# Keys and values of both halves projected together ahead of the loop, query pieces cut by column group, and the routing tables and down weights loaded inside the loop

## The diff under test

Keys and values of both halves come from one matmul for each column group, with 2 x 77 columns in place of 77, so a piece holds three column groups of both halves. A piece of queries now holds four column groups with all heads: 16 matmuls of 128 columns in place of 64 of 32. There are 16 pieces ahead of the loop and four in it (the queries of the second half, at steps 0 to 3); the second turning of the rows moves ahead of the loop too. The first scores wait for all query pieces of their half. ScalarE's order ahead of the loop changes with it, and so does that of VectorE. On the DMA queue the key copies of both halves come one after the other; the gate weights, bias and selection table are issued once three score tiles are used, and the down weights in four parts, each after one more attention output tile.

```diff
--- before.py
+++ after.py
@@ -41,8 +41,7 @@
 VC = 2 * HD + 1
 QUAD = 32
 GROUPS = P // QUAD
-PER_BANK = {"q": 4, "k": 6, "v": 6}
-OF_KIND = {"q": NH, "k": C, "v": C}
+PER_BANK = {"q": 4, "k": 3, "v": 3}
...
@@ -53,24 +52,17 @@
-        return [(kind, hf, n * u, min(n, OF_KIND[kind] - n * u), bank) for u, bank in enumerate(banks)]
-
-    k0, k1 = of("k", 0, (0, 1, 2)), of("k", 1, (4, 5, 7))
-    v0, q0 = of("v", 0, (3, 7, 6)), of("q", 0, (2, 4, 5, 6))
-    v1, q1 = of("v", 1, (7,) * 3), of("q", 1, (7,) * 4)
-    first = k0 + k1 + v0[:1] + q0 + v0[1:]
-    return first + q1[:1] + v1[:2] + q1[1:2] + v1[2:] + q1[2:]
+        return [(kind, hf, n * u, min(n, C - n * u), bank) for u, bank in enumerate(banks)]
+
+    k, v = of("k", None, (0, 1, 2, 3, 4, 5)), of("v", None, (7, 3, 6, 4, 5, 7))
+    return k + v[:1] + of("q", 0, (6, 2, 4, 5)) + v[1:] + of("q", 1, (7,) * 4)
 
 
 PIECES = pieces()
 
 
-def last_piece(kind, hf):
+def last_piece(kind, hf=None):
     return max(i for i, x in enumerate(PIECES) if x[:2] == (kind, hf))
-
-
-def queries_of(hf, h):
-    return [x[:3] for x in PIECES].index(("q", hf, h - h % PER_BANK["q"]))
 
 
 def same_bank_before(i):
...
@@ -269,13 +261,13 @@
         def piece_of(i):
             kind, hf, first, n, bank = PIECES[i]
             if kind == "q":
-                src = ps[:, bank, :].rearrange("p (x h) -> p x h", h=n)
-                tmp = high[:, i % RING, :].rearrange("p (x h) -> p x h", h=n)
-                return kind, src, tmp, QF[:, hf].rearrange("p c (x h) -> p (c x) h", h=NH)[:, :, first:first + n]
-            src = ps[:, bank, 0:SKV * n].rearrange("p (r c) -> p r c", c=n)
-            tmp = high[:, i % RING, 0:SKV * n].rearrange("p (r c) -> p r c", c=n)
+                src = ps[:, bank, :].rearrange("p (c x) -> p c x", c=n)
+                tmp = high[:, i % RING, :].rearrange("p (c x) -> p c x", c=n)
+                return kind, src, tmp, QF[:, hf, first:first + n]
+            src = ps[:, bank, 0:HALVES * SKV * n].rearrange("p (f r c) -> p f r c", f=HALVES, c=n)
+            tmp = high[:, i % RING, 0:HALVES * SKV * n].rearrange("p (f r c) -> p f r c", f=HALVES, c=n)
             dst = KF if kind == "k" else VF
-            return kind, src, tmp, dst[:, hf].rearrange("p (r c) -> p r c", c=C)[:, :, first:first + n]
+            return kind, src, tmp, dst[:, :].rearrange("p f (r c) -> p f r c", c=C)[:, :, :, first:first + n]
 
...
         WN, WHIGH = 4, {0: 0, 3: 1, 7: 2, 11: 3}
         WLN, WLOW0 = 8, 1
         LOW_ACT = 3
-        FIRST = last_piece("v", 0) + 1
-        FILL = {0: "x", 1: FIRST, 2: FIRST + 1, 3: FIRST + 2, 4: FIRST + 3, 5: FIRST + 4, 6: "v0", 7: FIRST + 5, 8: "v1",
-                9: FIRST + 6}
+        FIRST = last_piece("v") + 1
+        FILL = {0: FIRST, 1: FIRST + 1, 2: FIRST + 2, 3: FIRST + 3, 4: "v0", 5: "v1"}
 
 
 
...
@@ -313,18 +304,19 @@
             sp.dma_start(cb[:, :], cbf16).then_inc(s_cb, 16)
             sp.dma_start(ch[:, :], cf16).then_inc(s_cb, 16)
 
-            def spread_keys(hf):
-                sp.wait_ge(piece_ready, last_piece("k", hf) + 1)
-                sp.wait_ge(kz_zero, 1)
+            sp.wait_ge(piece_ready, last_piece("k") + 1)
+            sp.wait_ge(kz_zero, 1)
+            for hf in range(HALVES):
                 for g in range(GROUPS):
                     sp.dma_start(KZ[QUAD * g:QUAD * (g + 1), hf, g, :], KF[QUAD * g:QUAD * (g + 1), hf, :]).then_inc(k_quads[hf], 16)
-
-            spread_keys(0)
+            sp.wait_ge(scores_used, 3)
             sp.dma_start(gw[:, :], gwT).then_inc(s_gw, 16)
             sp.dma_start(gb[:, :], gbias.partition_broadcast(P)).then_inc(s_gw, 16)
             sp.dma_start(sel[:, :, :], csel).then_inc(s_gw, 16)
-            sp.dma_start(eds[:, :, :], ed).then_inc(s_ed, 16)
-            spread_keys(1)
+            for k in range(4):
+                a, b = UNITS * k // 4, UNITS * (k + 1) // 4
+                sp.wait_ge(o_ready, k + 1)
+                sp.dma_start(eds[:, a:b], ed[:, a:b]).then_inc(s_ed, 16)
 
             for hf in range(HALVES):
                 sp.wait_ge(o_ready, CHUNKS * (hf + 1))
...
@@ -466,24 +458,27 @@
                 act.wait_ge(y_ready, hf + 1)
                 act.dma_start(token_view(out, hf)[1], rows_of(y, hf, 1)).then_inc(s_out, 16)
 
+            def rows_copied(hf):
+                act.wait_ge(xnT_psum, hf + 1)
+                nc.scalar.copy(xnT[:, hf], ps[:, 6, :]).then_inc(xnT_ready, 1)
+
             magnitudes(0, s_eg)
             act.wait_ge(fac_ready, 1)
-            for i in range(3):
+            for i in range(5):
                 high_half(i)
-            for i in range(3, 6):
-                high_half(i)
-            act.wait_ge(xnT_psum, 1)
-            nc.scalar.copy(xnT[:, 0], ps[:, 6, :]).then_inc(xnT_ready, 1)
-            high_half(6)
-            for i in range(7, 11):
+            rows_copied(0)
+            for i in range(5, 11):
                 high_half(i)
             act.wait_ge(consts_set, 1)
             act.wait_ge(escale_ready, 1)
             exps(0)
-            high_half(11)
-            high_half(12)
+            for i in range(11, 13):
+                high_half(i)
+            exps(1)
+            for i in range(13, FIRST):
+                high_half(i)
+            rows_copied(1)
             magnitudes(1, s_eu)
-            exps(1)
             for t in range(NT):
                 if t + 2 < NT:
                     exps(t + 2)
...
@@ -786,36 +781,31 @@
                 what = FILL.get(at)
                 if isinstance(what, int):
                     low_half(what)
-                elif what == "x":
-                    v.wait_ge(xnT_psum, 2)
-                    nc.vector.tensor_copy(xnT[:, 1], ps[:, MISC, :]).then_inc(xnT_ready, 1)
                 elif what:
                     values_copied(1, int(what[1]))
 
             magnitudes()
             rows = rows_stats()
             peaks(0, 6, 4)
-            some_of(rows, 5)
+            some_of(rows, 2)
             beside(factors(), rows)
             all_of(rows)
             rows_norm(0)
-            for i in range(3):
+            for i in range(6):
                 low_half(i)
             rows_norm(1)
-            for i in range(3, 7):
+            for i in range(6, 11):
                 low_half(i)
             all_of(backward())
-            low_half(7)
-            low_half(8)
             all_of(shift(0))
-            low_half(9)
-            low_half(10)
+            for i in range(11, 13):
+                low_half(i)
             all_of(shift(1))
-            low_half(11)
-            low_half(12)
-            peaks(1, MISC, 2)
+            for i in range(13, FIRST):
+                low_half(i)
             for k in range(2):
                 values_copied(0, k)
+            peaks(1, MISC, 2)
             all_of(shift(2))
             weight_factors()
             stage = post(0)
...
@@ -874,15 +864,15 @@
                 kind, hf, first, n, bank = PIECES[i]
                 if same_bank_before(i) is not None:
                     pe.wait_ge(piece_ready, same_bank_before(i) + 1)
-                for c in range(C) if kind == "q" else range(first, first + n):
+                for c in range(first, first + n):
                     for g in range(GROUPS):
                         o = ps[QUAD * g:QUAD * (g + 1), bank]
                         if kind == "q":
-                            o = o[:, QUAD * c:QUAD * (c + 1)].rearrange("p (x h) -> p x h", h=n)
-                            src = xnT[:, hf].rearrange("p (x n) -> p x n", n=BH)[:, :, NH * g + first:NH * g + first + n]
+                            o = o[:, P * (c - first):P * (c - first + 1)].rearrange("p (x n) -> p x n", n=NH)
+                            src = xnT[:, hf].rearrange("p (x n) -> p x n", n=BH)[:, :, NH * g:NH * (g + 1)]
                         else:
-                            o = o[:, 0:SKV * n].rearrange("p (r c) -> p r c", c=n)[:, :, c - first]
-                            src = ctx_sb[:, hf, SKV * g:SKV * (g + 1)]
+                            o = o[:, 0:HALVES * SKV * n].rearrange("p (f r c) -> p f r c", f=HALVES, c=n)[:, :, :, c - first]
+                            src = ctx_sb[:, :, SKV * g:SKV * (g + 1)]
                         last = mm(o, wpad[:, KIND[kind], c], src, start=True, stop=True)
                 last.then_inc(piece_psum, 1)
 
...
@@ -912,34 +902,26 @@
             def fill(at):
                 what = FILL.get(at)
                 if isinstance(what, int):
-                    if FILL.get(at - 1) == "x":
+                    if what == FIRST:
+                        pe.wait_ge(wfac_ready, 1)
                         pe.wait_ge(xnT_ready, 2)
-                    elif FILL.get(at - 1) == "v0":
-                        pe.wait_ge(v_ready, 3)
-                    elif FILL.get(at - 1) == "v1":
-                        pe.wait_ge(v_ready, 4)
                     project(what)
-                elif what == "x":
-                    pe.wait_ge(wfac_ready, 1)
```

(35 more changed lines are left out.)

## What the kernel has to compute

```python
q = layernorm(x) @ wq.T; k = ctx @ wk.T; v = ctx @ wv.T      # reshaped to (b, 16, s, 8)
scores = einsum('bhqd,bhkd->bhqk', q, k) / sqrt(8)           # key index > query index masked
x = x + reshape(softmax(scores) @ v) @ wproj.T
z = layernorm(x)
topk_idx, topk_w = gate(z, gate_w, gate_bias)                # 2 of 4 groups, 8 of 32 experts, times 2.5
outs = (silu(z @ expert_gate.T) * (z @ expert_up.T)) @ expert_down.T     # for each expert
x = x + sum(topk_w * outs[topk_idx]) + shared_mlp(z)
```

## Baseline

| what | value |
|---|---|
| time, median of 3 runs (lowest to highest) | 203.46 us (203.43 to 204.46) |
| profiled execution: its own time / its span | 204.81 us / 203.0 us |
| busy share of the span: PE / VectorE / ScalarE / GpSimd | 77% / 67% / 47% / 22% |
| mean granted TensorE clock | 0.912 |
| instructions in the span | 6340 |
| float32 projection records on PE (line 886): queries / keys and values | x1024 / x512 |

### Its profile

How to read it: one execution, slowest core, us unless ns; L and a number is a source line. 1 busy time by engine, 2 the same in 40 slices (tenths; PEclk the granted TensorE clock), 3 DMA queues, 4 the chain that set the end, 5 groups by cost and what they waited for, 6 DMA issues and landing times.

```text
span 203.0 us, 6340 instructions
## 1 busy us (share of the span) xinstructions
PE 156.1 (77%) x2714; PEld 120.4 (59%) x2714; DVE 135.9 (67%) x367; ACT 96.2 (47%) x145; POOL 45.4 (22%) x40
## 2 busy tenths in 40 slices
PE   0776326696776775983377799999999999999992
PEld 0665325485776664873266377667666666777661
DVE  0599712499778768489659758777798555666661
ACT  2385113759788887494534522236423332222220
POOL 8100000225978556827340000000000000000000
PEclk9999975769999999699555899999999999999998
DMA  6942570000000001200000120000000200000001
GB/s 180 367 155 54 126 260 6 3 0 3 5 3 3 3 3 55 55 6 0 0 0 3 52 52 3 0 2 5 0 0 0 55 0 0 0 3 2 0 0 52
DMA packets 4956, 7.70 MB, mean 38 GB/s; under 512 B 2912, under 2 KB 3168, under 8 KB 4544
## 3 DMA queue, kind: packets, MB, share of 16 engines
q1 hardware_dynamic: 4336, 6.38, 10.1%
q10 hardware_dynamic: 592, 0.92, 1.9%
HBM read 5.61 MB, written 1.05 MB: 33 GB/s over the span
## 4 chain that ended last, share of the span: by engine, by line
PE 63%; DVE 17%; issue 12%; ACT 4%; DMA 2%; ACTq 0%
PE ps L1092 15%; PE ps L886 12%; PE ps L1070 7%; PE ps L1068 7%; PE ps L1069 7%; DVE mx L573 4%; PE ps L1081 3%; PE ps L945 2%; DMA wat<-wattn 2%; PE ps L961 2%; PE ps L946 2%; DVE Sm L574 2%; PE ps L976 1%; PE ps L1001 1%; DVE VF L746 1%
## 5 line engine op out<-in xcount | busy, mean ns | idle before, releaser
L509 ACT ACTIVATE sg<-ps,winv 128x512 f32<-128x512 f32 x34 | 23.4, 688 | 51.2 <-PE ps L1070 51.1
L1092 PEld LDWEIGHTS ps<-eds,hw 128*128 128x128 f32 x272 | 35.4, 192 | 6.2 <-DVE hw L857 1.6
L849 DVE SCALAR_TENSOR_TENSOR h<-ps,winv,sg 128x512 f32<-128x512 f32 x32 | 24.0, 749 | 19.2 <-ACT sg L509 19.2
L1092 PE MATMUL ps<-eds,hw 128*128 128x128 f32 x272 | 36.3, 276 | 0.5 <-DVE hw L857 0.5
L383 POOL TENSOR_TENSOR Pl<-P,Ph 128x616 f16<-128x616 f32 x16 | 21.7, 1353 | 49.1 <-ACT P L401 44.7
L1069 PE MATMUL ps<-xl,wh 128*128 128x512 f16 x68 | 26.3, 387 | 0.0
L1070 PE MATMUL ps<-xh,wl 128*128 128x512 f16 x68 | 26.3, 386 | 0.0
L1068 PE MATMUL ps<-xh,wh 128*128 128x512 f16 x68 | 26.3, 386 | 0.0
L857 DVE TENSOR_TENSOR hw<-h,ps 128x512 f32<-128x512 f32 x32 | 21.9, 684 | 1.1 <-PE ps L1081 0.3
L886 PE MATMUL ps<-xnT,wpad 128*32 128x32 f32 x1024 | 12.2, 207 | 13.3 <-issue 9.9
L886 PE MATMUL ps<-ctx_sb,wpad 128*32 128x77 f32 x512 | 13.4, 267 | 11.2 <-ACT wpad L436 6.5
(11 more groups left out here) (127 smaller groups left out, 246.4 us busy)
## 6 DMA issues: line engine op xcount, KB each, us to landing
egu<-eg SPq DMA_DIRECT2D x1, 1088.0 KB, 7.0
egu<-eu SPq DMA_DIRECT2D x1, 1088.0 KB, 9.0
eds<-ed SPq DMA_DIRECT2D x1, 1088.0 KB, 8.9
KZ<-KF SPq DMA_DIRECT2D x8, 77.0 KB, 6.6
x_sb<-x SPq DMA_DIRECT2D x4, 128.0 KB, 4.6
od<-On SPq DMA_DIRECT2D x2, 256.0 KB, 2.1
CT<-od SPq DMA_DIRECT2D x2, 256.0 KB
sel<-csel SPq DMA_DIRECT2D x1, 384.0 KB, 6.1
```

The costliest lines, as they stand in the source:

```text
L509: nc.scalar.activation(sg[:, n % 2], ps[:, n % 2, :], ACT.Silu, scale=winv[:, 0:1]).then_inc(silu_ready, 1)
L849: i = nc.vector.scalar_tensor_tensor(out=up_dst[:, m % 2], in0=ps[:, 2 + m % 2, :], scalar=winv[:, 1:2], in1=sg[:, m % 2], op0=ALU.mult, o ...
L1092: last = mm(ps[:, 6, P * r:P * (r + 1)], hw[:, n % 2, P * r:P * (r + 1)], eds[:, at], start=(at == 0 and r == 0), stop=(at == UNITS - 1 an ...
```

## A guess before measuring

TensorE's instruction supply was taken to bound the work ahead of the loop, with ScalarE next, and a serial chain the loop's piece steps. 203.5 - 3.2 - 5.0 = 195.3 us, less low-clock time 194.8 us; range 189 to 199.5 us.

## On the chip

New time over old: 0.9633, so faster.

The change made the kernel faster: 197.0 us median (196.39 to 197.31, 4 runs) against 203.96 us (203.43 to 206.36), ratio 0.9633 with a 95% interval of 0.955 to 0.9716. The spans of the profiled executions are 203.0 and 195.2 us, 7.8 us apart.

A forecast was written before the change was run, and what follows sets the result against it.

The forecast's parts named there:

- Bound by instruction supply ahead of the loop: Ahead of the loop: TensorE is limited by its instruction supply, standing 11.4 us in five gaps with no wait shown.
- Down weights out of that stretch, so that the gaps close: Ahead of the loop: less than half the TensorE instructions and the down weights moved out should close most gaps.
- ScalarE as the next limit, 3.2 us gained ahead of the loop: Ahead of the loop: ScalarE's serial chain ends near 39 us; fourth maximum at about 41.5 in place of 44.73 us.
- The loop, 5.0 us gained: Maxima 3 to 14: four steps with pieces at about 3.8 us, seven without at 3.2 to 3.4; 43.35 becomes 38.3 us.
- Nothing from the part behind the loop's projection: Feed-forward part behind the first output projection: it should keep its length.
- A little less time in the low-clock stretch, 0.5 us: Low-clock stretch: a little less time there takes the forecast from 195.3 to 194.8 us.
- The way to end slower: Gaps move into the loop beside table and down-weight transfers, and three extra pieces lengthen the work ahead: 205 us; slower 0.03.

## Afterwards

### Why the prediction was right

Marks of time in this section are the starts of VectorE's row maxima: that of score tile 3 ends the work ahead of the loop, and eleven steps of the loop lie between it and that of tile 14. A "piece" is one PSUM bank of projected queries, keys or values.

**The main cause.** The kernel is faster by 7 us (197.0 against 203.96 us) because TensorE has far fewer instructions for the queries and because fewer steps of the loop carry a piece. In the two profiled executions, 7.8 us apart, 1.43 us were gained up to the maximum of tile 3, 5.44 us in the eleven steps and 0.93 us behind them. Fewer steps with a piece are most of the loop's gain: with three value pieces left out of the kernel before, those steps fell from 43.35 to 39.09 us and the time to 199.97 us (ratio 0.9802, 0.9723 to 0.9881). Without the fewer instructions the rest of the change did not pay: with every query matmul cut into four again and all else of the change kept, the kernel took 207.63 us, 4.1 us more than the 203.53 us of the kernel before on the same chip. The maximum of tile 3 started at 49.28 us in place of 43.30 us, and the eleven steps behind it took 40.83 us in place of 37.91 us. How much of this loss is the gaps and how much the clock stays open, as that run also spent 30.7 us between 5 and 64 us at the lower clock level, against 10.2 us.

**Bound by instruction supply ahead of the loop: right, as far as the runs show it.** Before the change TensorE stood 11.4 us between 5 and 60 us in front of projections with nothing shown that it waited for; 11.0 us of it lay ahead of the loop and one gap of 0.45 us in it. After the change none of that is left. With the query matmuls cut into four, consecutive ones on different column groups, 4.6 us came back in front of projections ahead of the loop, 1.6 us in front of the first scores, and 3.35 us in the loop. Two whole query pieces ahead of the loop ran at the lower clock there, 1.94 us each, against 1.21 us for 119 of a piece's 128 records at the full clock. The clock had fallen before the first of these gaps, so the gaps are not shown to be its cause. The rows for instruction loading move with this, in packets and MB: first the kernel before, then the changed one, then the one with query matmuls cut.

```profile
q8 instruction: 21, 0.34, 0.7%
```

```profile
q8 instruction: 13, 0.21, 0.4%
```

```profile
q8 instruction: 19, 0.31, 0.6%
```

The change has 2054 instructions fewer in the span and 8 of these packets fewer; the cut brought back 1536 instructions and 6 packets, 256 to a packet both times. That the gaps are waits for instructions is an inference: no row names the cause, but they come and go with the number of instructions. A second run fits it. With the four parts of each query matmul in succession on one column group, the four query pieces kept TensorE busy for 11.5 us in place of 7.7 us, the gaps up to the first scores shrank from 6.2 to 3.4 us, and the first scores started at 32.39 us against 31.56 us: the same number of instructions took nearly the same time to get through, however long the matmuls were. The Trainium skill, "Runtime: NRT & Kernel Launch", section "Instruction fetch mechanics", says that an engine's instructions are refilled in blocks of 16 KiB and that crossing a block is mostly hidden. The trace agrees with the size (0.34 MB in 21 packets is 16 KB each) but, if the gaps are what they seem, not with "mostly hidden" for lists of small matmuls: here a gap took up to 4.6 us.

**Down weights out of that stretch, so that the gaps close: half right.** In the kernel before, the transfers do lengthen the gaps: with their new place alone it took 201.63 us (ratio 0.9872, 0.9799 to 0.9946), the longest gap fell from 4.6 to 2.2 us, and the maximum of tile 3 started at 41.69 us in place of 44.73. In the changed kernel they no longer matter: with the old place put back it took 196.52 us, and that maximum started at 43.49 against 43.30 us. The two parts act on the same wait, and the shorter list had closed it already. So their gains do not add up.

**ScalarE as the next limit, 3.2 us gained ahead of the loop: right in the main, the term too large and one link wrong.** 1.43 us arrived, and 0.89 us of the miss is the first projection's late start, 7.38 against 6.49 us, which also varied between 6.3 and 7.6 us in the other runs. The prediction put the first scores at 25 us, the end of ScalarE's chain near 39 us and the maximum of tile 3 2.5 us behind it; measured were 26.09 us, 39.7 us and 3.6 us. The chain's last link, a 2 us pass of magnitudes on ScalarE, did not hold the changed kernel. The chain that ended last left ScalarE at 36.45 us, with the last exponentials and one high half, and ran on over three low halves on VectorE (2.35 us), the turning of the values and their copy (start us, us):

```profile
35.82 0.64 ACT high L437
...
36.48 2.35 DVE VF L741 x3
```

Ahead of the loop 11.0 us of gaps closed and little came out, 2.3 us if counted from the first projection on. Three more pieces, all query pieces of the half ahead of the first scores, and two pairs of exponentials in ScalarE's order stand there now; of these only ScalarE's order was tested. Taking the first exponentials behind two high halves and the second behind three more and a row copy brought the maximum of tile 3 from 43.30 to 41.07 us and the time to 193.96 us (ratio 0.9525 against 0.9633). There the magnitude pass did hold TensorE, for 1.8 us.

**The loop, 5.0 us gained: right in sum, by two errors that cancel.** The four steps with a piece were put at 3.8 us and took 4.2 us (43.30 to 60.16 us for four). The seven without were put at 3.3 us and took 3.0 us on average (60.16 to 81.21 us for seven), from 2.07 to 4.49 us. That the sum came within 0.4 us is in part luck. The shorter matmuls gave a step almost nothing: a query piece went from 1.30 us to 1.08 us on TensorE, but the step is a chain of that piece, the scores, a 0.80 us maximum, a 0.80 us subtraction and a 0.74 us low half, and every other link stayed. Without a piece the chain is shorter. In the window below (us from the start; busy us and instructions of TensorE, its weight loads, VectorE, ScalarE and GpSimd; then clock and DMA) ScalarE is busy throughout, which points to it as the next limit; no run took work off it in the loop.

```profile
70.00:80.00 10.00, 7.24 (x132) 5.95 (x129) 8.54 (x18) 10.00 (x17) 7.62 (x7) 1.00 0.19 54
```

**Nothing from the part behind the loop's projection: nearly right.** From the maximum of tile 14 to the end it took 114.92 us before and 113.99 us after.

**A little less time in the low-clock stretch, 0.5 us: a term with no row behind it.** The long stretch at the lower level (1.2 GHz) behind the loop's last maxima lasted 17.1 us in both kernels. Ahead of the loop and at its start the kernel spent 13.7 us at that level before and 10.2 us after, and another 3.4 us late in the loop before; no run shows what that is worth in time. The measured time lies 2.2 us over the forecast of 194.8 us, most of it from the work ahead of the loop.

**The way to end slower did not happen as told.** It had the gaps move into the loop. For the changed kernel no wait of TensorE's matmuls without a releaser is listed between 5 and 110 us. But its second half, more work ahead of the loop, is visible. With many instructions and late transfers, the old arrangement reached the maximum of tile 3 at 41.69 us and the new one at 49.28 us, 7.6 us later, part of which may be the lower clock of that run. The fewer instructions paid 6.0 us of that back. With its query matmuls cut again, the new arrangement was the slower case.

### What to carry to other kernels

Count instructions where one engine issues many short ones: a gap with no releaser in front of a small matmul is a hint that the list, not the array, is the limit. Here the same columns in a quarter of the query matmuls removed it. Two cures for one wait (fewer instructions, less traffic beside them) may be worth the larger of the two and not the sum, as they were here. When a wait of one engine closes, read the next engine's order at once: here a reordering of ScalarE took the time from 197.0 to 193.96 us, on another chip (ratio to the kernel before 0.9633 and 0.9525).

### What the runs showed of the hardware

The order of small matmuls over the column groups doubled the time of a piece. At the full clock a query piece of 128 records of 32 columns took 2.74 us with the four parts of each matmul in succession on one 32-column group. With the group changed each time, one took 1.30 us in the kernel before, and 119 of its records took 1.21 us in the changed one with its query matmuls cut. The Trainium skill, "TensorE: Matmul & The Clock Gate", part 3 on packing small matmuls, says that small matmuls on different tiles of the array run concurrently. The runs agree, and here half of the speed was lost when neighbours in the list shared a group.
